# Linear-attention layer: the denominator matmuls behind the fourth value projection, the reciprocal in front of the first masks

## The diff under test

On TensorE the call of `denominators()` moves from behind the second Hadamard product to behind the fourth value projection, and ScalarE's bias moves with it. On VectorE the first butterfly moves in front of the last running sum and the second one behind it; the reciprocal moves from behind the second butterfly to behind the fourth, which is directly in front of the first masks.

```diff
@@ ScalarE
                     hadamard_odd(t)
-                    if t == 1:
-                        act.wait_ge(den_full, i + 1)
-                        wait(act, inv_stored, 16 * i)
-                        act.activation(den[:], ps_y[1][:], ACT.Identity, bias=eps_scaled[:, 0:1]).then_inc(den_ready, 1)
                 keys_by_token(0)
                 hadamard_odd(TILES - 1)
                 values(TILES - 1)
+                act.wait_ge(den_full, i + 1)
+                wait(act, inv_stored, 16 * i)
+                act.activation(den[:], ps_y[1][:], ACT.Identity, bias=eps_scaled[:, 0:1]).then_inc(den_ready, 1)
@@ VectorE (butterfly() is now defined above this loop)
+                            if m == KC - 1:
+                                butterfly(0)
                             dve.wait_ge(k_ready, KC * i + m + 1)
                             dve.tensor_tensor_scan(z_cum[:, m, :], phi_k[:, m, :], phi_k[:, m, :], z_carry[:, m:m + 1],
                                                    ALU.add, ALU.bypass).then_inc(z_ready, 1)
 
+                            if m == KC - 1:
+                                butterfly(1)
                             dve.wait_ge(z_ready, KC * i + m + 1)
...
-                for t in range(TILES):
-                    butterfly(t)
-                    if t == 2:
-                        quantise(0)
-                    if t == 1:
-                        dve.wait_ge(den_ready, i + 1)
-                        dve.reciprocal(den[:], den[:]).then_inc(inv_ready, 1)
+                butterfly(2)
+                quantise(0)
+                butterfly(3)
+                dve.wait_ge(den_ready, i + 1)
+                dve.reciprocal(den[:], den[:]).then_inc(inv_ready, 1)
@@ TensorE
                 for t in range(TILES - 1):
                     project_v(t)
                     hadamard(t)
-                    if t == 1:
-                        denominators()
                 transpose_k(0)
                 hadamard(TILES - 1)
                 project_v(TILES - 1)
+                denominators()
```

More of the change, by code:

```diff
@@ L653, in step, with butterfly @@
                 dve.tensor_scalar(z_carry[:], source[:], carry_on[:, bass.ds(i, 1)], None, ALU.mult).then_inc(zc_ready, 1)
+                def butterfly(t):
+                    dve.wait_ge(u_odd_ready, TILES * i + t + 1)
+                    wait(dve, u_sums, 2 * (TILES * i + t - 1))
+                    dve.tensor_tensor(u_pair[:, t % 2, :, 0, :], pairs(ps_u[t % 2])[:, :, 0, :], u_odd[:],
+                                      ALU.add).then_inc(u_pairs, 1)
+                    dve.tensor_tensor(u_pair[:, t % 2, :, 1, :], pairs(ps_u[t % 2])[:, :, 0, :], u_odd[:],
+                                      ALU.subtract).then_inc(u_pairs, 1)
                 wait(dve, y_full, TILES * i)
@@ L675, in step @@
                             add_projections(i - 1, TILES - 1)
[L677 to L684, removed]
                 def quantise(t):
```

## The program it belongs to

```python
xn = layernorm(x)                       # x: 8 x 2048 x 512, f32
phi_q, phi_k = elu(xn @ Wq.T) + 1, elu(xn @ Wk.T) + 1    # 16 heads of 32
v = xn @ Wv.T
# chunks of 128 tokens, causal inside a chunk, running sums across chunks
A   = tril(phi_q @ phi_k.T)
num = A @ v + phi_q @ S_prev            # S_prev: sum of phi_k^T v over earlier chunks
den = A.sum(-1) + phi_q @ Z_prev + 1e-6 # Z_prev: sum of phi_k over earlier chunks
attn = (num / den) @ Wp.T + bp
# a second branch: Hadamard transform, 4-bit quantised activations, ternary weights
h   = xn @ H
s   = max(|h|) / 7                      # one scale per token
ffn = (clip(round(h / s), -8, 7) * s) @ ternary(weight).T
out = x + attn + ffn
```

## Baseline

| | |
|---|---|
| Time, median of 3 runs | 2418.08 us (2416.59 to 2418.53) |
| Span of the profiled execution | 2416.1 us |
| TensorE matmul (PE) busy | 2235.4 us, 93% |
| VectorE (DVE) busy | 1798.1 us, 74% |
| GpSimd (POOL) busy | 1417.9 us, 59% |
| ScalarE (ACT) busy | 1225.3 us, 51% |
| PE waiting at the denominator matmuls (L863) for `qz` (L673) | 122.8 us in 31 waits, the longest 4.0 |
| Twelve matmuls of one projection, in the chain | 2.59 us |

### One profiled run, no edit

How to read it: one execution, slowest core, us unless ns; L and a number is a source line. 1 busy time by engine, 2 the same in 40 slices (tenths; PEclk the granted TensorE clock), 3 DMA queues, 4 the chain that set the end, 5 groups by cost and what they waited for, 6 DMA issues and landing times.

```text
span 2416.1 us, 56694 instructions
## 1 busy us (share of the span) xinstructions
PE 2235.4 (93%) x20818; PEld 1267.9 (52%) x20818; DVE 1798.1 (74%) x3146; ACT 1225.3 (51%) x2103; POOL 1417.9 (59%) x1245
## 2 busy tenths in 40 slices
PE   6999999999999999999999999999999999999997
PEld 3554555544555554555445555455554455554554
DVE  6777777877778777778777787777787777877776
ACT  5455554545544455545455444555444554445552
POOL 4665566655556555556555565655665555656565
PEclk9999999999999999999999999999999999999999
DMA  3343223433224442234332233422333222443223
GB/s 115 84 106 105 63 63 84 105 105 85 63 62 105 105 105 66 59 84 105 105 81 67 61 105 105 105 62 59 88 105 105 75 73 61 105 105 101 62 59 94
DMA packets 166794, 208.35 MB, mean 86 GB/s; under 512 B 15984, under 2 KB 114416, under 8 KB 166768
## 3 DMA queue, kind: packets, MB, share of 16 engines
q1 hardware_dynamic: 166768, 208.01, 32.6%
HBM read 72.68 MB, written 34.60 MB: 44 GB/s over the span
## 4 chain that ended last, share of the span: by engine, by line
PE 64%; DVE 28%; issue 4%; ACT 3%; POOL 0%; DVEq 0%; DMA 0%; POOLq 0%; ACTq 0%
PE ps_p L822 21%; PE ps_o L822 13%; DVE z_cum L667 8%; DVE z_cum L673 7%; PE ps_y L993 5%; PE ps_y L987 5%; PE ps_p L928 5%; DVE phi_k L659 5%; PE ps_o L972 5%; PE ps_t L787 3%; PE ps_y L863 2%; DVE a_sb L718 2%; PE ps_t L877 2%; PE ps_kv L952 1%; DVE den L712 1%
## 5 line engine op out<-in xcount | busy, mean ns | idle before, releaser
L378 POOL TENSOR_TENSOR xn<-phi_q,xn 128x512 f16<-128x512 f32 x128 | 154.1, 1204 | 370.3 <-ACT xn L466 370.3
L659 DVE SCALAR_TENSOR_TENSOR phi_q<-phi_e,phi_scale,phi_z 128x512 f32<-128x512 f32 x128 | 96.9, 757 | 319.8 <-ACT phi_e L483 319.8
L392 POOL TENSOR_TENSOR y_lo<-y_sb,y_hi 128x512 f16<-128x512 f32 x128 | 148.3, 1158 | 308.7 <-ACT y_hi L529 308.7
L718 DVE TENSOR_TENSOR a_sb<-ps_p,causal 128x512 f32<-128x512 f32 x512 | 325.2, 681 | 0.5
L378 POOL TENSOR_TENSOR k_lo<-phi_k,k_hi 128x512 f16<-128x512 f32 x128 | 197.8, 1545 | 172.1 <-ACT k_hi L466 172.1
L478 ACT ACTIVATE phi_e<-ps_p,g_neg 128x512 f32<-128x512 f32 x256 | 175.3, 685 | 216.7 <-PE ps_p L822 216.7
L346 POOL TENSOR_TENSOR u_round<-u_pair 128x256 f32<-128x256 f32 x256 | 179.0, 725 | 101.0 <-DVE u_pair L683 101.0
L480 ACT ACTIVATE phi_z<-ps_p,phi_scale,g_qk 128x512 f32<-128x512 f32 x256 | 197.3, 771 | 0.0
L822 PE MATMUL ps_p<-xt_hi,wq_hi 128*128 128x512 f16 x512 | 194.6, 380 | 2.6 <-DVE wp_lo L631 2.6
L822 PE MATMUL ps_o<-wp_hi,y_hi 128*128 128x512 f16 x512 | 194.1, 379 | 1.6 <-DVE both L580 0.9
L822 PE MATMUL ps_p<-xt_lo,wq_hi 128*128 128x512 f16 x512 | 194.8, 380 | 0.0
(11 more groups left out here) (172 smaller groups left out, 5430.3 us busy)
## 6 DMA issues: line engine op xcount, KB each, us to landing
q_stack<-xn SPq DMA_DIRECT2D x384, 128.0 KB, 2.3
x_in<-in_L_attn_x_dram SPq DMA_DIRECT2D x32, 1024.0 KB, 5.7
k_stack<-k_hi SPq DMA_DIRECT2D x256, 128.0 KB, 2.4
z_cum<-den_rows SPq DMA_DIRECT2D x128, 256.0 KB, 4.9
out_dram<-xb SPq DMA_DIRECT2D x32, 1024.0 KB, 4.4
k_stack<-k_lo SPq DMA_DIRECT2D x128, 128.0 KB, 2.4
q_stack<-in_L_attn_Wq_dram SPq DMA_DIRECT2D x1, 1024.0 KB, 7.3
q_stack<-in_L_attn_Wk_dram SPq DMA_DIRECT2D x1, 1024.0 KB, 9.5
```

The source lines that it names most:

```text
L378: pool.tensor_tensor(lo[:, m, :], phi[:, m, :], hi[:, m, :], ALU.subtract).then_inc(lo_ready, 1)
L659: dve.scalar_tensor_tensor(out=phi[:, m, :], in0=phi_e[:, m % 2, :], scalar=phi_scale[:, w:w + 1], in1=phi_z[:, m % 2, :], op0=ALU.mult, o ...
L718: dve.tensor_tensor(a_sb[:, m, :].rearrange("p (h n) -> p h n", h=HPB), ps_p[m % 2][:].rearrange("p (h n) -> p h n", h=HPB), causal[:, :]. ...
```

## Expected

TensorE, busy nearly throughout a group of about 73 us, would idle for late masks and the division's loads: 0.8 us likeliest per group, 26 us over 32 groups, giving 2444 us, range 2422 to 2462 us.

## On the chip

New time over old: 1.017, so slower.

The changed kernel takes 2459.51 us (median, 2457.92 to 2459.93) against 2418.31 us: 41 us more, a ratio of 1.017 (95% interval 1.0156 to 1.0185).

A forecast was written before the change was run, and what follows sets the result against it.

The forecast's parts named there:

- masks 0.8 us later: VectorE, reciprocal directly before the first masks: it ends near 1119.55 us, masks start 0.8 us later and TensorE idles there.
- a division that waits for its loads: Reciprocal's DRAM round trip: reciprocal ends 4 us later, loads land near 1128 us, past the first division at 1127.06.
- the time turns up again: TensorE's 3.97 us gap before the denominators leaves its queue; idle time reappears before scores (0,2) and (0,3), awaiting masks.
- The 0.3 us that GpSimd's earlier diagonal was to give back: GpSimd's diagonal is ready earlier, returning about 0.3 us of the masks' 0.8 us delay.
- The sum, 0.8 us per group or 26 us: Both delays together: 0.3 to 1.3 us per group, 0.8 likeliest; 32 groups give 26 us.
- The way to the other side: Reciprocal starts by 1115.0 us and division finds loads landed: some 0.4 us per group won, 2405 us; chance of faster 0.12.

## Review

### Why the direction was right, and which term was mis-sized

The main cause of the 41 us is the late place of the reciprocal. With it cut out, the kernel after falls from 2459.5 to 2378.9 us, while the same cut in the kernel before changes nothing (2417.2 against 2417.7). The rest of the change, the denominators behind the fourth value projection and the butterflies around the running sum, gains: 38 us between the two kernels without the reciprocal. The reciprocal's 3.35 us used to lie where VectorE would have waited for TensorE; now they lie on the way from the denominators to two consumers, the first masks and, through DRAM, the first division.

The forecast had this cause, the direction and the range right. The two delays that it added up, masks 0.8 us later and a division that waits for its loads, did not show in the measured pair, so that its 26 us lie near the 41 measured is in part luck.

- **That the time turns up again, with the reciprocal in front of the masks: right.** TensorE's 3.97 us gap ahead of the denominators became 2.32 us ahead of the first scores and 1.36 us ahead of the third. The forecast knew only the second. The first ends with the landing of the last stacked key: in every group the scores start 0.09 to 0.30 us behind it. The work that moved ahead merely arrived early.
- **Masks 0.8 us later than before: the mis-sized term.** It priced the denominators at 2.0 us, their old duration, which was one at half clock: the profile gives a granted clock of 0.50 for that stretch. Behind the value projection they took 1.10 us, and that takes the 0.8 us away. The group it started from was also a quick one, with masks 12.18 us after the last cast of k; the middle of the groups is 13.14 us, against 12.14 us in the kernel after, so that the masks came 1.0 us earlier there. The delay is seen only with the clock held in both kernels by unread matmuls: then the masks are 1.03 us later than in the old order.
- **The clock: not in the forecast at all.** The new gaps put the low clock (0.56) on the first chunk's products, which took 6.62 us from the third scores to the second chunk; with the gaps filled that stretch took 4.13 us. This is what the measured kernel shows in place of the late masks. Yet the old order had its low clock too: with their gaps filled by matmuls that nobody reads, the old kernel goes from 2418 to 2364 us, the new one from 2459 to 2425, and the 41 us between them become 61. The Trainium skill, page "TensorE: Matmul & The Clock Gate" (Part 1), has the array at 1.2 GHz when idle and at 2.4 GHz when kept busy; the trace agrees, with 0.50 behind the old gap and 0.995 over the whole span with the new gaps filled.
- **The division waits for its loads: right as a bound, hidden in the measured run.** The loads were forecast to land about 21.4 us after the last cast of k, and in the middle of the groups they landed after 21.35. But the slow first chunk delays the division itself to 22.43 us, and its wait is 0.6 us in all. With the gaps filled it is 46.7 us, and with the reciprocal behind the first two masks 115.5 us, at 2564.6 us in all. The way from the reciprocal's end to the division is 9.0 us in the filled kernel (1126.75 to 1135.72 us), of which the store of 32 KB takes 1.8 us and the loads 4.9 us from issue to landing. The Trainium skill, page "DMA: Bandwidth & Descriptors" (Anatomy of one DMA), gives a transfer that GpSimd issues a fixed part of about 2 us; this store goes through SyncE's queue, and its 1.8 us are near that.
- **The 0.3 us that GpSimd's earlier diagonal was to give back: about right.** TensorE's weight loads waited 7.8 us for it in 31 groups before, and not at all after.
- **The sum, 0.8 us per group or 26 us:** measured are 1.22 us per group. The 41 us are 22.9 us more idle time of TensorE and 19.0 us more busy time for the same matmuls (from the spans and busy times of the two profiles); the forecast had the idle time alone.
- **The way to the other side, a reciprocal that starts by 1115.0 us and a division that finds its loads landed:** the loads had landed, but the reciprocal started at 1136.88 - 21.44 = 1115.44 us on the old group's time (21.44 is the distance of the two casts), 0.4 us too late.

### What to carry to other kernels

Before an operation is moved into "free" time, ask what its old place cost: an engine that would have waited anyway hid 3.35 us per group there, and neither of the two later places that were tried did. Follow the result to all its consumers, the DMA trip included: with the first chunk at full clock the next wait (the division for its loads, 46.7 us) came out at once. And a duration read right behind a gap may be one at half clock; look at the granted clock of that stretch before adding it up elsewhere. One group may not stand for all: the traced group of before had its masks 1.0 us earlier than the middle of the groups.

### What the runs showed of the hardware that was not expected

Extra work made kernels faster. Seventeen unread matmuls per group in TensorE's 4 us gap took the kernel before from 2417.7 to 2364.3 us, 2.2% less, and the granted clock over the span from 0.961 to 0.996. In the traced group of the kernel after, the clock fell behind two gaps of 2.32 and 1.36 us with 1.25 us of work between them. The second gap wasn't needed: with the reciprocal cut out of that kernel only the first of the two was left (2.34 us in the group shown), and in each of the 31 groups after the first group the clock still fell, in this gap or just behind it, though mostly for less time. Without the reciprocal the scores and products of the first chunk ran at 0.74 (the third number from the right):

```profile
1103.16:1109.73 6.57, 6.57 (x103) 5.17 (x104) 5.33 (x11) 1.77 (x3) 6.29 (x7) 0.74 0.66 160
```
